# Four-layer graph network: 21 gathered rows and a fourth selection for tiles 0 to 3, and layer 2's sums with 198 columns a product

### What does this kernel compute?

```python
# x: (8, 1024, 128), adj: (8, 1024, 1024)
h = relu(layernorm(x))                              # before every layer
# layer 0: S = 25 neighbours of lowest number
idx = top_k(where(adj != 0, -arange(N), -inf), 25)
agg = max(h[idx]); x = x + relu(concat(h, agg) @ W0 + b0)
# layer 1 (elu behind it) and layer 3
wh = h @ W; e = leaky_relu(s1[:, None] + s2[None, :], 0.2)
x = x + [elu](softmax(where(adj > 0, e, -9e15)) @ wh)
# layer 2: 4 heads of 32
hh = (h @ W2.T + b2).reshape(B, N, 4, 32)
x = x + concat over heads of softmax(where(adj == 1, leaky_relu(l_src + l_dst), NEG)) @ hh
```

### What does the change do?

For tiles 0 to 3 of every graph but the first 21 rows are gathered and not 22, and a fourth rank is selected, so the first half has four units and the later ones are renumbered. The additional `pick`, and a `fold` ahead of it, stand among layer 2's preparation.

In layer 2 the three bf16 parts are no longer added in PSUM by separate products: one product a head has 3 x 66 = 198 columns, and one more of 198 columns has the negated features of both heads. The three parts lie side by side in PSUM; ScalarE scales 99 columns at a time and not 33, and VectorE adds six values for each result with a reduction in place of the addition of two. The bias product covers only the 12 score columns and not all 140; the 128 feature columns of the bias are added to the residual by VectorE at layer 2's second turn.

```diff
--- before.py
+++ after.py
@@ -14,7 +14,7 @@
 AX = mybir.AxisListType
 
 S = 25
-FIRSTS = (22, 22)
+FIRSTS = (21, 22)
 FIRST_0 = 15
 EPS = 1e-5
 SLOPE = 0.2
@@ -100,8 +100,8 @@
     CODES = {(1, 5): 4, (2, 10): 6, (3, 6): 8}
     LISTS = {(1, 0): 3, (1, 6): 4, (2, 0): 5, (2, 11): 6, (3, -1): 7, (3, 6): 8}
     MAXIMA = {(1, 2): 0, (2, -1): 1, (2, 3): 2, (2, 7): 3, (2, 14): 4, (3, 1): 5, (3, 7): 6}
-    ONE_HOTS = {(1, 5): (0,), (2, -1): (1, 2), (2, 10): (3,), (2, 12): (4,), (3, -1): (5,)}
-    UNIT_MAXIMA = {(2, -1): 0, (3, 0): 4, (3, 1): 5}
+    ONE_HOTS = {(1, 5): (0,), (2, -1): (1, 2), (2, 10): (4,), (2, 12): (5,), (3, -1): (6,)}
+    UNIT_MAXIMA = {(2, -1): 0, (3, 0): 5, (3, 1): 6}
     HALF_NORMS = ((1, 6), (2, 13))
     EARLY = 2
 
@@ -221,6 +221,7 @@
         numer = cols[:, 0:2 * (C + 1)].rearrange("p (k c) -> p k c", k=2)
         y = cols[:, 2 * (C + 1):4 * C + 2].rearrange("p (k c) -> p k c", k=2)
         y_exp = cols[:, 4 * C + 2:6 * C + 2].rearrange("p (k c) -> p k c", k=2)
+        wide = cols[:, 2 * (C + 1):2 * (C + 1) + 24 * (C // 2 + 2)].rearrange("p (i s k c) -> p i s k c", i=4, s=2, k=3)
         halves = cols[:, 8 * C:8 * C + 8 * (C + 1)].rearrange("p (k s c) -> p k s c", k=4, s=2)
 
 
@@ -246,7 +247,7 @@
 
         ps_wa = [ps_s[:, 0, :], ps_acc[:, 0, :], ps_acc[:, 1, :]]
 
-        unit_out = [ps_s[:, 0, :], ps_acc[:, 0, :], ps_acc[:, 1, :], ps_s[:, 0, :], ps_s[:, 1, :], ps_s[:, 0, :]]
+        unit_out = [ps_s[:, 0, :], ps_acc[:, 0, :], ps_acc[:, 1, :], ps_acc[:, 0, :], ps_s[:, 0, :], ps_s[:, 1, :], ps_s[:, 0, :]]
 
         def unit_bank(b, u):
 
@@ -789,10 +790,13 @@
                         part[:, :, c * W:(c + 1) * W].rearrange("p k (q s d) -> p k q s d", s=2, d=D1)[:, :, :, 1, :],
                         -1.0, None, ALU.mult).then_inc(nparts_ready, 1)
                     mark_edges(0, range(c * TC, (c + 1) * TC))
+                    if more and not c:
+                        fold(b + 1, 1)
+                        pick(b + 1, 3)
                 HG = H // GROUPS[layer]
                 if more and layer == 2:
-                    fold(b + 1, 1)
                     fold(b + 1, 2)
+                    fold(b + 1, 3)
                 for g in range(1, HG):
                     mark_edges(g, range(T))
 
@@ -810,6 +814,9 @@
                         continue
 
                     n = b * NA + A0[layer] + i
+                    if layer == 2 and i == 1:
+                        step(nc.vector.tensor_tensor(xc[:, :, :], xc[:, :, :],
+                                                     b2_all[:, 0:C].unsqueeze(1).to_broadcast([P, T, C]), ALU.add))
                     dve.wait_ge(acc_used, n + 1)
 
                     if more and layer == 3:
@@ -817,9 +824,13 @@
                     step.settle()
                     if layer == 3 and i == T // 2 + 1:
                         dve.wait_ge(x_done, 2 * b + 1)
-                    pair = halves[:, i % 4 - 1:i % 4 + 1, :, 0:HG * D1]
-                    nc.vector.tensor_tensor(numer[:, :, 0:HG * D1], pair[:, :, 0, :], pair[:, :, 1, :], ALU.add)\
-                      .then_inc(pairs_used, 1)
+                    if layer == 2:
+                        pair = wide[:, i % 4 - 1:i % 4 + 1].rearrange("p i s k c -> p i c (s k)")
+                        nc.vector.tensor_reduce(numer[:, :, 0:HG * D1], pair, AX.X, ALU.add).then_inc(pairs_used, 1)
+                    else:
+                        pair = halves[:, i % 4 - 1:i % 4 + 1, :, 0:HG * D1]
+                        nc.vector.tensor_tensor(numer[:, :, 0:HG * D1], pair[:, :, 0, :], pair[:, :, 1, :], ALU.add)\
+                          .then_inc(pairs_used, 1)
                     dve.wait_ge(pairs_used, b * (NA // 2) + (A0[layer] + i + 1) // 2)
                     nv = numer[:, :, 0:HG * D1].rearrange("p k (h d) -> p k h d", d=D1)
 
@@ -1155,9 +1166,14 @@
 
                     act.wait_ge(pairs_used, b * (NA // 2) + (A0[layer] + i) // 2 - 1)
                 acc = ps_acc[:, i % 2, 0:2 * HG * D1].rearrange("p (h s d) -> p h s d", h=HG, s=2)
+                acc_w = ps_acc[:, i % 2, 0:HG * 6 * (C // 4 + 1)].rearrange("p (h k s d) -> p h k s d", h=HG, k=3, s=2)
                 for g in range(HG):
                     at = t * H + g0 + g
                     for s, e in enumerate((e1, e2)):
+                        if layer == 2:
+                            ins = nc.scalar.activation(wide[:, i % 4, s, :, g * D1:(g + 1) * D1], acc_w[:, g, :, s, :],
+                                                       ACT.Copy, scale=e[:, at:at + 1])
+                            continue
                         ins = nc.scalar.activation(halves[:, i % 4, s, g * D1:(g + 1) * D1], acc[:, g, s, :],
                                                    ACT.Copy, scale=e[:, at:at + 1])
                 ins.then_inc(acc_used, 1)
@@ -1396,7 +1412,7 @@
                     ins = nc.tensor.matmul(ps_w[t % 2][:, 0:WW], hT[:, t * P:(t + 1) * P], wr[layer][:, :],
                                            start=True, stop=(layer != 2))
                     if layer == 2:
-                        ins = nc.tensor.matmul(ps_w[t % 2][:, 0:WW], one[0:1, 0:1].to_broadcast([1, P]), b2_all[0:1, :],
+                        ins = nc.tensor.matmul(ps_w[t % 2][:, C:WW], one[0:1, 0:1].to_broadcast([1, P]), b2_all[0:1, C:WW],
                                                start=False, stop=True)
                     ins.then_inc(wh_ps, 1)
 
@@ -1448,11 +1464,14 @@
                     pe.wait_ge(wh_sb, b * 24 + 16)
                     unit(b + 1, 1)
                     unit(b + 1, 2)
+
+                    pe.wait_ge(unit_used, units(b + 1, 2))
+                    unit(b + 1, 3)
                 if more and layer == 3:
-                    unit(b + 1, 4)
-
-                    pe.wait_ge(unit_used, units(b + 1, 4))
                     unit(b + 1, 5)
+
+                    pe.wait_ge(unit_used, units(b + 1, 5))
+                    unit(b + 1, 6)
                 WJ = 2 * H * D1
                 HG = H // GROUPS[layer]
 
@@ -1460,7 +1479,6 @@
 
                     t, g0 = i % T, i // T * HG
                     acc = ps_acc[:, i % 2, 0:2 * HG * D1]
-                    acc_v = acc.rearrange("p (h s d) -> p h s d", h=HG, s=2)
                     if layer != 2:
                         for k in range(3):
                             for side in range(2):
@@ -1470,17 +1488,16 @@
                                                        part[:, k, at:at + D1], start=(j == k == side == 0),
                                                        stop=(j == T - 1 and k == 2), skip_group_check=True)
                         return ins
+                    acc = ps_acc[:, i % 2, 0:HG * 6 * D1].rearrange("p (h k c) -> p h k c", h=HG, k=3)
                     for g in range(HG):
-                        for k in range(3):
-                            at = j * WJ + (g0 + g) * 2 * D1
-                            nc.tensor.matmul(acc[:, g * 2 * D1:(g + 1) * 2 * D1],
-                                             edges[:, g0 + g, j, t * P:(t + 1) * P], part[:, k, at:at + 2 * D1],
-                                             start=(j == g == k == 0), stop=False, skip_group_check=True)
-                    for k in range(3):
-                        at = j * (WJ // 2) + g0 * D1
-                        ins = nc.tensor.matmul(acc_v[:, :, 1, :], mask[:, j, t * P:(t + 1) * P],
-                                               npart[:, k, at:at + HG * D1].rearrange("p (h d) -> p h d", h=HG),
-                                               start=False, stop=(j == T - 1 and k == 2), skip_group_check=True)
+                        at = j * WJ + (g0 + g) * 2 * D1
+                        nc.tensor.matmul(acc[:, g], edges[:, g0 + g, j, t * P:(t + 1) * P], part[:, :, at:at + 2 * D1],
+                                         start=(j == g == 0), stop=False, skip_group_check=True)
+                    at = j * (WJ // 2) + g0 * D1
+                    ins = nc.tensor.matmul(acc[:, :, :, D1:2 * D1].rearrange("p h k d -> p k h d"),
+                                           mask[:, j, t * P:(t + 1) * P],
+                                           npart[:, :, at:at + HG * D1].rearrange("p k (h d) -> p k h d", h=HG),
+                                           start=False, stop=(j == T - 1), skip_group_check=True)
                     return ins
 
                 for i in range(GROUPS[layer] * T):
```

### What did one profiled run look like?

How to read it: one execution, slowest core, us unless ns; L and a number is a source line. 1 busy time by engine, 2 the same in 40 slices (tenths; PEclk the granted TensorE clock), 3 DMA queues, 4 the chain that set the end, 5 groups by cost and what they waited for, 6 DMA issues and landing times.

```text
span 2120.1 us, 50183 instructions
## 1 busy us (share of the span) xinstructions
PE 1674.0 (79%) x20517; PEld 1259.4 (59%) x20517; DVE 1585.6 (75%) x3976; ACT 1086.1 (51%) x2161; POOL 1476.2 (70%) x1366
## 2 busy tenths in 40 slices
PE   4879687877879587986888778896878878885786
PEld 2435556666567465675475565674666764764575
DVE  4897767868787768778778687777778787876564
ACT  3232547535655438535565357455484355543473
POOL 4787777777777777777777777777777777871000
PEclk7989889988899788997899888896999887995798
DMA  6346322333223332233223432233322332220000
GB/s 211 114 174 220 90 68 56 76 93 89 60 47 88 89 79 55 60 90 91 67 57 79 91 89 59 55 87 81 79 57 69 99 80 50 46 63 14 1 3 11
DMA packets 93177, 163.54 MB, mean 77 GB/s; under 512 B 25618, under 2 KB 59028, under 8 KB 90900
## 3 DMA queue, kind: packets, MB, share of 16 engines
q0 software_dynamic: 43264, 88.69, 18.3%
q1 hardware_dynamic: 49684, 71.65, 10.3%
HBM read 139.27 MB, written 20.97 MB: 76 GB/s over the span
## 4 chain that ended last, share of the span: by engine, by line
PE 30%; DVE 24%; POOL 21%; issue 12%; ACT 11%; DMA 1%; DVEq 0%; ACTq 0%; SPq 0%; POOLq 0%
POOL gathered L478 21%; PE ps_acc L1468 8%; ACT edges L1096 5%; PE ps_x L1410 3%; PE ps_acc L1396 3%; PE ps_s L1279 3%; PE ps_acc L1476 3%; DVE edges L710 3%; DVE edges L713 3%; DVE part L779 2%; PE ps_s L1306 2%; ACT cols L1161 2%; PE ps_acc L1481 1%; PE ps_acc L1399 1%; PE ps_x L1319 1%
## 5 line engine op out<-in xcount | busy, mean ns | idle before, releaser
L478 POOL DMA_INDIRECT gathered<-h_table,index x1352 | 1473.7, 1090 | 437.3 <-issue 410.8
L1468 PE MATMUL ps_acc<-part,edges 128*128 128x129 bf16 x6144 | 399.9, 226 | 105.9 <-DVE edges L713 105.2
L1468 PEld LDWEIGHTS ps_acc<-part,edges 128*128 128x128 bf16 x6144 | 377.9, 101 | 123.4 <-issue 93.0
L1476 PE MATMUL ps_acc<-part,edges 128*128 128x66 bf16 x6144 | 306.0, 198 | 55.2 <-DVE edges L722 43.8
L1161 ACT ACTIVATE cols<-ps_acc,t_neg 128x33 f32<-128x33 f32 (+1 forms) x384 | 130.9, 353 | 365.0 <-PE ps_acc L1468 257.1
L1476 PEld LDWEIGHTS ps_acc<-part,edges 128*128 128x128 bf16 x6144 | 273.7, 101 | 65.4 <-DVE aggT L645 29.8
L1096 ACT ACTIVATE edges<-ps_x,s_steep 128x1024 bf16<-128x1024 f32 x256 | 267.5, 1131 | 25.3 <-PE ps_x L1410 24.5
L1481 PE MATMUL ps_acc<-npart,mask 128*128 128x66 bf16 x3072 | 273.0, 200 | 0.0
L722 DVE TENSOR_TENSOR edges<-edges,mask 128x1024 bf16<-128x1024 bf16 x256 | 166.6, 691 | 34.6 <-ACT edges L1096 31.0
L1306 PE MATMUL ps_s<-edges,h_part 128*128 128x512 bf16 x672 | 165.8, 408 | 6.8 <-DVE aggT L642 6.8
L1481 PEld LDWEIGHTS ps_acc<-npart,mask 128*128 128x128 bf16 x3072 | 169.7, 101 | 0.0
(11 more groups left out here) (160 smaller groups left out, 2809.7 us busy)
## 6 DMA issues: line engine op xcount, KB each, us to landing
adj_in<-in_adj_dram SPq DMA_DIRECT2D x64, 512.0 KB
gathered<-h_table,index POOLq DMA_INDIRECT x1352
h_table<-edges SPq DMA_DIRECT2D x16, 1024.0 KB, 6.4
edges<-in_x_dram SPq DMA_DIRECT2D x8, 512.0 KB, 5.1
x_next<-h_table SPq DMA_DIRECT2D x32, 128.0 KB
h<-h_table SPq DMA_DIRECT2D x32, 128.0 KB
x_next<-in_x_dram SPq DMA_DIRECT2D x8, 512.0 KB
out_dram<-xc SPq DMA_DIRECT2D x16, 256.0 KB, 3.3
```

The lines of the kernel that those rows point to most:

```text
L478: nc.gpsimd.indirect_dma_start(out=gathered[:, t % SLOTS, k * C:(k + 1) * C], out_offset=None, in_=rows, in_offset=bass.IndirectOffsetOnAx ...
L1468: ins = nc.tensor.matmul(acc[:, side * D1:(side + 1) * D1], edges[:, 2 * side, j, t * P:(t + 1) * P], part[:, k, at:at + D1], start=(j == ...
L1476: nc.tensor.matmul(acc[:, g * 2 * D1:(g + 1) * 2 * D1], edges[:, g0 + g, j, t * P:(t + 1) * P], part[:, k, at:at + 2 * D1], start=(j == g ...
```

### How long did it take before?

| what | value |
|---|---|
| measured time, median of 3 | 2129.74 us |
| profiled execution, time / span | 2121.84 us / 2120.1 us |
| GpSimd busy over the span | 1476.2 us (70%), 1352 gathers |
| TensorE busy | 1674.0 us (79%), 20517 products |
| VectorE busy | 1585.6 us (75%) |
| ScalarE busy | 1086.1 us (51%) |
| mean granted TensorE clock | 0.856 of full speed |
| one graph's period, 1369 to 1613 us | 244.0 us: PE 198.55, VectorE 189.24, ScalarE 132.26, GpSimd 189.60 us busy |
| the last graph, 1914 to 2120 us | 206.0 us: PE 143.85, VectorE 113.81, ScalarE 104.80 us busy |
| chain of waits from 100 to 720 us | gathers 64.1%, issue 19.4% |

### What happened to the run time?

Slower: a run takes 2.4% more time than it did.

The changed kernel takes 2179.57 us (median of 4 runs, 2178.51 to 2180.97) against 2129.28 us: a ratio of 1.0235, with a 95% interval from 1.0217 to 1.0253. It is 50 us slower. The profiled spans, 2176.8 and 2120.1 us, lie 56.7 us apart: the profiled execution of the kernel before, 2121.84 us, was the quickest of its runs, so stretches are compared within the profiles and totals by the measured medians.

What follows compares the result with a forecast made beforehand. From about 620 us the computation was taken to bound the kernel, narrowly over the gathers. About +4.5 us a graph over five or six graphs made +25 us, less about 5 us from the earlier stretch: 2150 us, range 2115 to 2172.

Steps and rivals of the forecast that it cites:

- The sum: Whole graph: 4.8 + 3 - 2 - 1, written as about +4.5 us a graph while the computation sets the pace.
- That the computation, not the gathers, sets the pace: From about 620 us on, TensorE, ScalarE and VectorE set the period, by a hair over GpSimd's gathers.
- a first stretch in which the gathers alone were to set the pace: Before about 620 us: the gather-bound stretch gives back about 5 us.
- The cost of the reduction: VectorE, last four pairs of layer 2: 1.2 us more for each pair of turns, 4.8 us a graph.
- The fourth selection: Ahead of layer 2's first sums: pick 1.2, fold 0.6 and unit 5.2 us, of which 3 us on the path.
- the credit of 3 us a graph: Layer 2's products: shorter bias product gives perhaps 2 us, wider products about 1 us on the path.
- the number of graphs: Whole run: five or six graphs pay about +4.5 us each, making +25 us.
- The last graph: End of the run: the last graph, which has no selection, gives back about none.

Runs made afterwards that it cites:

- the selection part alone: Kernel before with 21 rows for tiles 0 to 3 and the fourth unit, layer 2's sums, evictions and bias unchanged: 2133.26 us, ratio 1.0030.

### Why was the prediction right in direction and too small?

The forecast was 2150 us, 20 us slower; the kernel got 50 us slower. The main cause of the 50 us is VectorE's reduction of six values a result, which takes 1.59 us where the addition of two took 0.30 us. With the reductions replaced by that addition (which leaves four of the six values out), and everything else of the change kept, the kernel took 2143.86 us and not 2179.57 us; by the ratios to the kernel before, each measured beside it, that is 1.50 of the 2.35 per cent, 32 us. Layer 2's sums run in turns of one output tile, and VectorE adds and divides for two turns together. The last four pairs of turns, where VectorE is the limit, went from 19.4 to 24.7 us in each graph. The rest is the fourth selection and the wider products with what came along with them. With the ratios of the runs times 2127 us:

| step | kernel | ratio to before | step in us |
|---|---|---|---|
| 21 rows gathered, no fourth selection | 2119.50 us | 0.9965 | -7 |
| with the fourth selection | 2133.26 us | 1.0030 | +14 |
| with wide products, 99-column evictions, bias in the residual, two values added | 2143.86 us | 1.0085 | +12 |
| with the reduction of six values: the whole change | 2179.57 us | 1.0235 | +32 |

By the intervals of the ratios the last two steps are uncertain by about 5 us each.

Point by point:

- The sum. The prediction's terms were 4.8 us a graph for the reductions, 3 for the fourth selection, -2 for the shorter bias product and -1 for the wider products. They add up to 4.8 and not to the 4.5 that it wrote, a slip of 2 us in all. A graph grew by 7.3 us in the traces.
- That the computation, not the gathers, sets the pace held. With the gathers shortened and nothing added the kernel took 2119.5 us, so 7.5 of the 39 us came, and GpSimd waited 51.3 us for VectorE. The prediction put this gain at 5 us, from a first stretch in which the gathers alone were to set the pace. The size is close by luck: with the shorter gathers the first two periods were no shorter (244.5 and 245.8 us against 242.8 and 245.2 us).
- The cost of the reduction was put at 1.2 us for each pair and 4.8 us a graph, from a neighbouring reduction of 768 values. It measured 1.3 and 5.3 us. Only the four pairs of the last stretch count; the other four hide behind ScalarE and TensorE, since the stretch from the first sums to the ninth turn took 42.1 us with the reductions and without. The Trainium skill, VectorE: DVE Perf Modes, Rules for kernel authors, says of this operation on a hot path "Expect 1× — it's the slowest DVE op." The trace agrees that it is slow, with 2.0 ns a value against 1.15 ns a result for an elementwise maximum; that nothing is slower, no run here shows. The Trainium skill, VectorE: DVE Perf Modes, The perf-mode tier table, gives 2293 ns for an fp32 tensor_tensor of 2048 elements at 1×, and in proportion an estimate for 792 values would be 0.89 us. The trace has 1.59 us, and the measurement decides.
- The fourth selection was put at 3 us a graph on the path. The first sums began 2.1 us later, and 0.9 us of that came back in the turns behind them. TensorE's wait ahead of the sums had shrunk from about 4.1 to 1.0 us, and the first sums ran at a granted clock of 1.00 and not of 0.50 to 0.58. The graph grew by 1.7 us (242.0 to 243.7). The kernel with the selection part alone took 2133.26 us, 14 us above the one without the unit. Too high by about one microsecond a graph.
- The step that failed is the credit of 3 us a graph: 2 for the shorter bias product and 1 for the wider products, with nothing put against it. With everything but the reductions this part added 0.5 us a graph (243.7 to 244.2) and 2.3 us in the last one (122.8 to 125.1); between the medians it is 10.6 us. About 1.1 us did come where the bias products lie (159.5 to 158.4 us up to the scores). The wide products take 0.26 us for an input tile at full clock where nine took 0.275 us, and no stretch got shorter by it (the last four pairs: 19.4 and 19.5 us). Against it, ScalarE's evictions, 64 in a graph, rose from 0.35 to 0.40 us each, and VectorE got an addition of 1.22 us for the bias, which stands ahead of the first pair of turns: from the first sums to the ninth turn 41.1 became 42.1 us. How much of that is the one and how much the other was not measured. Another 0.6 us lies between the scores and the first sums, where score products ran at a lower clock: in one graph four of them took 1.88 us at 1.00 without the wide products and 2.85 us with them, 0.53 in the first 2.1 us. So 3.5 us a graph were missing in the sum, 24 us over seven graphs; the selection, priced too high, hid a part of it.
- The second wrong step is the number of graphs. The prediction charged five or six, on the ground that the chain of waits ran through the gathers up to 620 us. But the computation was level with the gathers there as well, with about the same 244 us a graph, so all seven paid (the first two periods grew by 9.8 and 5.5 us): one or two graphs more are 7 to 15 us. The last graph was put at nothing, and took 3.7 us more (122.7 to 126.4).

The products themselves are no surprise: they stream 594 columns for an input tile in either form. The Trainium skill, TensorE: Matmul & The Clock Gate, Step-by-step: what each phase is for, states that throughput is one streamed column a cycle; the trace agrees, with 0.26 us for 594 columns at 2.4 GHz, where 594 / 2.4 GHz is 0.2475 us. The nine short products had lost only 0.0275 us to being nine (0.275 us from one input tile to the next), as the lines of one input tile of the kernel after (0.26 us from start to start) show beside the 0.18 + 0.09 us of before:

```profile
1632.16 0.25 PE L1497 MATMUL ps_acc<-npart,mask 128*128 128x198 bf16 x1
1632.24 0.34 PE L1494 MATMUL ps_acc<-part,edges 128*128 128x198 bf16 x2
1632.42 0.25 PE L1497 MATMUL ps_acc<-npart,mask 128*128 128x198 bf16 x1
```

What stays open: between the medians the wide products with their evictions and the bias cost 10.6 us, between the profiled spans (2137.1 and 2131.2 us) 5.9 us, and the lengths of the stretches explain the latter. The profiled execution with two values added was the quickest of its four (2138.8 us; the others 2142.7 to 2146.7) and had the highest mean granted clock (0.853; the others 0.846 to 0.852), so the other 5 us lie in executions without a trace. What moved their clock was not tried. In part for the same reason the reductions are worth 39.7 us between the profiled spans and 32 us by the ratios.

### What carries over to other kernels?

When sums that PSUM added for nothing are spread over more columns, some other engine has to add them: price that first, from a row of the same operation, and look whether this engine is the limit in a stretch (here VectorE was busy for 18.4 of 19.6 us, and every microsecond added counted). Fewer and wider products brought little here, where nine short ones took 0.275 us for 594 columns and three wide ones 0.26 us. Price also what comes along with a saving: the wider evictions and the separate addition of the bias cost about as much here as the shorter bias product gave. Where two engines keep the same pace, a saving on one is worth only the distance to the other, and a cost on the path of the other is paid, also in stretches whose chain of waits names the first one.

### What did the hardware show that was not expected?

VectorE's reduction over the innermost axis of a rearranged fp32 view costs 1594 ns for 792 values and 1470 ns for 768, about 2.0 and 1.9 ns a value, while the elementwise maximum with 1408 results takes 1614 ns, 1.15 ns a result. By an estimate from these rows, five additions of 132 results at 0.30 us would have cost about as much as one reduction of six; this was not run.

ScalarE's evictions show how little their width matters: 33 columns took 0.35 us and 99 columns 0.40 us. A delay ahead of a stage can come back in part: with the sums starting 2.1 us later, the stage behind ended only 1.2 us later. The delay was work for TensorE, which filled its wait of about 4.1 us down to 1.0 us, and the first sums then had a granted clock of 1.00 and not of 0.50 to 0.58.
